# Cross-attention and channel mixing on 8 cores: denser loads, plain fp32 products in place of split ones, scores by key, and a new order of instructions

## The chip, the cores and the metric

The kernel runs on the 8 NeuronCores of one Trainium2 chip. Each core has five engines that take their own instruction streams: PE (TensorE, matrix products), DVE (VectorE), ACT (ScalarE), POOL (GpSimd) and SP (SyncE, which issues transfers here). The cores do not talk to each other. The metric is the device time of the slowest core.

## The reference

32 batches of 256 tokens with 256 features attend to 77 context rows each; then a gated channel-mixing block follows. Both have a residual.

```python
# per batch; x 256x256, ctx 77x256
n = layernorm(x)
xp, yp = relu(n @ W.T + b), relu(ctx @ W.T + b)
att = softmax(where(mask, -inf, xp @ yp.T))
x = x + att @ ctx
n = layernorm(x)
prev = shift_down_one_token(n)
xr, xk = mu_r * n + (1 - mu_r) * prev, mu_k * n + (1 - mu_k) * prev
r = sigmoid(xr @ W_r.T)
x = x + r * (square(relu(xk @ W_k.T)) @ W_v.T)
```

## The kernel before

Each core owns four batches, `b` = 0 to 3, of two tiles of 128 tokens each. All waits are semaphores written by hand, and the order of each engine's stream is the order of the calls at the end of its block. Nothing is scheduled automatically; an engine that waits holds up all that stands behind it.

SP issues 15 loads in one row: W of the projection, then for each batch the feature-major copy `xT` and the token-major copy `x` (256 KB each), the context in both layouts (`y`, `yT`), W once more in its own layout (`w_nat`, for row sums), and the three weights of the second block. In DRAM `x_tok` is [128, 8, 256], so the two tiles of a batch are 2 KB pieces at a pitch of 8 KB. `xT` and the weights lie densely.

Stage 1, the projection of x. The layer norm is not applied first. PE multiplies W by the raw `xT`, and adds mean and bias afterwards: xp = relu(W x - mean * rowsum(W) + std * b), with 1/std put into the scale of the exponential. Mean and std come from `bn_stats` on DVE and a `pow` on POOL; they are split into fp32r parts, turned by `transpose_ms` into `ms_rows` (6 rows), and `add_mean_bias` adds the product of `wb_rows` and `ms_rows`.

A product in "three passes" splits both operands in a high part (rounded to fp32r) and a low part (the difference), and sums high x high, high x low and low x high. `project_x` does so with the parts HH, LH and HL, `project_y` likewise, and `parts3` for key, r and value products. High parts are casts on ACT or DVE, low parts are differences on POOL or DVE (`inputs_low`, `weight_low`, `mix_low`, `value_low`). Key products of batches 0, 2 and 3 (`PLAIN_K`) are single fp32 products of unsplit operands.

Stage 2, attention. `scores` puts tokens on the partitions (128 x 77 a tile) and first multiplies a row of ones by a mask row. DVE takes the greatest score (`greatest`, `scale_greatest`), ACT the exponential with its sum, PE turns the probabilities, ACT copies them, `attend` multiplies by `y`, and `residual1` on DVE gives `x1`.

Stage 3, channel mixing. Statistics of `x1`, `spread2` (pow on POOL), `norm2`, `transpose_z` on PE; ACT scales by mu (`scale_z`), DVE adds the token before (`add_before`); `channel_k`, relu, square; `channel_r`, tanh; `channel_kv`; then `gate`, `residual2` and the store. PE starts with ten products of zeros.

Of the kernel before, what the change touches and what calls it, by code (L numbers as in the profile page):

```python
# [11 lines left out]
P = 128  # L23
BATCHES, L, D, K = 32, 256, 256, 77
# [7 lines left out]
ROWS = 6  # L32
PAD = 96


PLAIN_K, PLAIN_R = (0, 2, 3), ()
SPLIT_NORM = (0, 2)
WARM = 10


def build_program():
# [5 lines left out]
    x_tok = dram("x_tok", [P, T, D])  # L47
# [5 lines left out]
    w_rows = dram("w_rows", [P, C, D])  # L53
    mask = dram("mask", [1, NB * K], U8)
    out = dram("out", [P, T, D], kind="ExternalOutput")

    es = ExitStack()
    with es:  # L58
# [39 lines left out]
        x1 = sb("x1", [P, T, D])  # L98

        xn2 = sb("xn2", [P, T, D])  # L100
        shift2 = sb("shift2", [P, T])
        R_, K_ = 0, 1
        mix = [sb("mix_r", [P, NB, C, L]), sb("mix_k", [P, NB, C, L])]
        mix_hi = [sb("mix_r_hi", [P, NB, C, L], F32R), sb("mix_k_hi", [P, NB, C, L], F32R)]
        mix_lo = [sb("mix_r_lo", [P, NB, C, L], F32R), sb("mix_k_lo", [P, NB, C, L], F32R)]
        k_relu = x[:, :, :].rearrange("p t d -> p (t d)").rearrange("p (b c l) -> p b c l", b=NB, c=C)
        k_act = sb("k_act", [P, NB, C, L])
        k_hi, k_lo = sb("k_hi", [P, NB, C, L], F32R), sb("k_lo", [P, NB, C, L], F32R)
        th = sb("th", [P, T, D])
        gated = xp[:, :, :].rearrange("p c n -> p (c n)").rearrange("p (t d) -> p t d", t=T)  # L110


        bank = [es.enter_context(nc.psum_tensor(f"bank{i}", [P, 512], F32)) for i in range(8)]

# [3 lines left out]
        u_bank = [bank[0], bank[1], bank[2], bank[3]]  # L118
        yp_bank = [bank[4], bank[5]]
        wb_bank, ms_bank = bank[6], [bank[7], bank[6], bank[7], bank[6]]  # L120
        sc_bank = [bank[4], bank[5], bank[4], bank[5]]
        probT_bank = [bank[0], bank[1], bank[2], bank[3]]
        attn_bank = [bank[0], bank[1], bank[2], bank[3]]
        zT_bank = [bank[7], bank[6], bank[7], bank[6]]
        k_bank = [bank[4], bank[5], bank[4], bank[5]]
        r_bank = [bank[0], bank[2], bank[0], bank[2]]
        kv_bank = [[bank[1]] * TB, [bank[3]] * TB, [bank[1]] * TB, [bank[3], bank[7]]]


        w_nat_loaded = sem("w_nat_loaded")  # L130
        w_loaded = [sem(f"w_loaded{m}") for m in range(4)]
        xT_loaded = [sem(f"xT_loaded{a}") for a in range(NB)]
        x_loaded = [sem(f"x_loaded{a}") for a in range(NB)]
        y_loaded, yT_loaded = sem("y_loaded"), sem("yT_loaded")
        cols_loaded, mask_loaded, stored = sem("cols_loaded"), sem("mask_loaded"), sem("stored")
        ident_ready, zeros_ready, table_loaded = sem("ident_ready"), sem("zeros_ready"), sem("table_loaded")
        exponents_ready, ones_ready = sem("exponents_ready"), sem("ones_ready")
        pad_ready, mask_ready = sem("pad_ready"), sem("mask_ready")

        warmed, wbT_done, msT_done = sem("warmed"), sem("wbT_done"), sem("msT_done")  # L140
        u_done, yp_done, sc_done = sem("u_done"), sem("yp_done"), sem("sc_done")
        probT_done, attn_done, zT_done = sem("probT_done"), sem("attn_done"), sem("zT_done")
        k_done, r_done, kv_done = sem("k_done"), sem("r_done"), sem("kv_done")

        w_hi_ready = [sem(f"w_hi_ready{m}") for m in range(4)]
        w_lo_ready = [sem(f"w_lo_ready{m}") for m in range(4)]
        xT_hi_ready = [sem(f"xT_hi_ready{b}") for b in range(NB)]
        xT_lo_ready = [sem(f"xT_lo_ready{b}") for b in range(NB)]
        yT_hi_ready, yT_lo_ready = sem("yT_hi_ready"), sem("yT_lo_ready")

        wb_ready, wb_hi_ready, wb_parts_ready, wb_rows_ready = (
# [16 lines left out]
        def by_batch(name):  # L168
            return [[sem(f"{name.format(kind)}{b}") for b in range(NB)] for kind in "rk"]
# [8 lines left out]
        def tiles(b):  # L178
            return slice(TB * b, TB * b + TB)
# [774 lines left out]
```

## Time and profile before

| what | value |
|---|---|
| median of 3 runs | 67.47 us (67.16 to 67.88) |
| the profiled execution: span of its slowest core, 6 | 65.1 us |
| around the span, against the median | 2.4 us |
| spans of the eight cores | 59.7 to 65.1 us |
| busy: PE, weight loads of PE, DVE, ACT, POOL | 53.1, 43.9, 42.1, 30.3, 31.3 us |
| read from HBM, written | 4.04, 1.05 MB |

An engine's busy time is its share of the slowest core's span. The profile names tiles without their numbers, so `bank` is any PSUM bank, and `xp` also stands for `gated`, which shares its memory.

### The profile page before, as it was taken

Reading aid. Unit: us, or ns where it says so; the run is one execution under the profiler, and the core shown is the slowest. Engines: PE = TensorE matmul, PEld = TensorE weight load, DVE = VectorE, ACT = ScalarE, POOL = GpSimd, SP = SyncE. Lnnn points to the kernel's source line nnn. Section 1 sums busy time; section 2 is a strip of 40 time slices with the busy share of each in tenths; the row PEclk is TensorE's granted clock in tenths of the full one; section 3 lists DMA queues with packets and bytes.
Section 4 is the critical chain, followed back from the end, with each engine's and each line's share of the span. In section 5 each row is a group of like instructions: output and inputs, shape, how many; then the busy total and the mean of one; then the engine's idle time right before and its main releaser. Section 6 shows DMA issues by size and latency. Waiting matters only on the chain.

```text
span 65.1 us, 1301 instructions; the slowest of 8 cores (59.7 to 65.1 us)
## 1 busy us (share of the span) xinstructions
PE 53.1 (82%) x303; PEld 43.9 (67%) x304; DVE 42.1 (65%) x121; ACT 30.3 (47%) x76; POOL 31.3 (48%) x51
## 2 busy tenths in 40 slices
PE   0999914999589999998999999997979999994000
PEld 0334904988378899685896789995859899983000
DVE  2320337033888389999849918989695999998400
ACT  0912073346115365036959907965929569600000
POOL 4959248904329887562200770887910525207000
PEclk9999998569999999999655579999999999999955
DMA  0678889899960000000000000000000000044491
GB/s 0 174 244 117 244 227 110 160 351 266 341 237 20 10 0 5 0 0 5 0 0 0 0 0 0 10 0 5 0 0 0 0 0 0 0 161 161 154 152 26
DMA packets 2895, 5.17 MB, mean 80 GB/s; under 512 B 379, under 2 KB 635, under 8 KB 2888
## 3 DMA queue, kind: packets, MB, share of 16 engines
q1 hardware_dynamic: 2824, 5.09, 30.3%
q8 instruction: 3, 0.05, 0.3%
q14 instruction: 4, 0.03, 0.2%
q0 software_dynamic: 64, 0.00, 0.1%
HBM read 4.04 MB, written 1.05 MB: 78 GB/s over the span
## 4 chain that ended last, share of the span: by engine, by line
PE 46%; DMA 17%; DVE 9%; issue 8%; SPq 6%; POOL 4%; DVEq 2%; ACT 1%; POOLq 0%; ACTq 0%
DMA x<-x_tok 17%; PE bank L825 11%; PE bank L778 7%; PE bank L711 5%; PE bank L713 4%; PE bank L712 4%; PE bank L794 4%; PE bank L808 3%; PE bank L741 3%; POOL rstd L254 3%; DVE xn L556 2%; DVE x L535 2%; PE bank L776 1%; DVEq L58 1%; PE bank L786 1%
## 5 line engine op out<-in xcount | busy, mean ns | idle before, releaser
L270 POOL TENSOR_TENSOR mix_r_lo<-mix_r,mix_r_hi 128x512 fp32r<-128x512 f32 x3 | 3.8, 1275 | 10.2 <-ACT mix_r_hi L387 5.4
L485 DVE BATCH_NORM_STATS2 bn<-x 128x6 f32<-128x256 f32 x8 | 3.0, 418 | 7.2 <-DMA x<-x_tok 7.1
L825 PE MATMUL bank<-mix_k,w 128*128 128x256 f32 x24 | 7.2, 464 | 0.1
L825 PEld LDWEIGHTS bank<-mix_k,w 128*128 128x128 f32 x24 | 5.5, 237 | 1.3 <-issue 0.4
L778 PE MATMUL bank<-yp,xp 128*128 128x77 f32 x32 | 6.2, 323 | 0.0
L869 PE MATMUL bank<-zeros 128*128 128x512 bf16 x10 | 4.4, 626 | 1.7 <-POOL zeros L211 1.7
L236 POOL TENSOR_TENSOR mv<-ve,half 128x2 f32<-128x2 f32 x4 | 3.0, 739 | 4.6 <-DVE ve L496 4.6
L778 PEld LDWEIGHTS bank<-yp,xp 128*128 128x128 f32 x32 | 4.9, 218 | 0.4
L382 ACT ACTIVATE mix_k<-bank,cols 128x256 f32<-128x256 f32 x8 | 3.4, 471 | 3.2 <-PE bank L808 3.2
L225 POOL TENSOR_TENSOR xT_lo<-xT,xT_hi 128x512 fp32r<-128x512 f32 x3 | 3.8, 1270 | 2.1 <-DVE ve L496 2.1
L276 POOL TENSOR_TENSOR k_lo<-k_act,k_hi 128x512 fp32r<-128x512 f32 x3 | 3.9, 1297 | 1.9 <-DVE k_act L580 1.9
L711 PE MATMUL bank<-w_hi,mix_r_hi 128*128 128x256 f32 x16 | 4.8, 298 | 0.0
L711 PE MATMUL bank<-w_hi,k_hi 128*128 128x256 f32 x16 | 4.7, 294 | 0.0
L280 POOL TENSOR_TENSOR w_lo<-w,w_hi 128x512 fp32r<-128x512 f32 x3 | 4.2, 1397 | 0.9 <-DVE w_hi L471 0.9
L535 DVE SCALAR_TENSOR_TENSOR x<-bank,inv_sum,x 128x256 f32<-128x256 f32 x8 | 3.5, 472 | 1.7 <-PE bank L794 1.7
L713 PE MATMUL bank<-w_hi,k_lo 128*128 128x256 f32 x16 | 4.5, 281 | 0.0
L712 PE MATMUL bank<-w_lo,k_hi 128*128 128x256 f32 x16 | 4.5, 281 | 0.0
L713 PE MATMUL bank<-w_hi,mix_r_lo 128*128 128x256 f32 x16 | 4.5, 280 | 0.0
L712 PE MATMUL bank<-w_lo,mix_r_hi 128*128 128x256 f32 x16 | 4.5, 280 | 0.0
L556 DVE TENSOR_SCALAR xn<-x,mv,rstd 128x256 f32<-128x256 f32 x6 | 3.9, 679 | 0.8 <-POOL rstd L254 0.7
L254 POOL TENSOR_TENSOR rstd<-ve,neg_half 128x2 f32<-128x2 f32 x4 | 3.1, 784 | 2.6 <-DVE ve L551 2.6
L349 ACT ACTIVATE xp<-bank 128x512 f32<-128x512 f32 x4 | 2.4, 593 | 4.2 <-PE bank L748 4.2
(110 smaller groups left out, 149.5 us busy)
## 6 DMA issues: line engine op xcount, KB each, us to landing
w<-w_in SPq DMA_DIRECT2D x4, 256.0 KB, 10.3
xT<-x_feat SPq DMA_DIRECT2D x4, 256.0 KB, 9.2
x<-x_tok SPq DMA_DIRECT2D x4, 256.0 KB, 10.7
out<-xp SPq DMA_DIRECT2D x3, 256.0 KB, 3.5
yT<-y_feat SPq DMA_DIRECT2D x1, 308.0 KB, 7.0
y<-y_tok SPq DMA_DIRECT2D x1, 308.0 KB
w_nat<-w_rows SPq DMA_DIRECT2D x1, 256.0 KB, 6.0
out<-xp SPq DMA_DIRECT2D x2, 128.0 KB, 3.5
```

The costliest lines, as they stand in the source:

```text
L225: pool.tensor_tensor(xT_lo[:, b], xT[:, b], xT_hi[:, b].bitcast(F32), ALU.subtract).then_inc(xT_lo_ready[b], 1)
L254: pool.tensor_tensor(rstd2[:, q], ve2[:, q], neg_half[:, q], ALU.pow).then_inc(rstd2_ready, 1)
L276: pool.tensor_tensor(k_lo[:, b], k_act[:, b], k_hi[:, b].bitcast(F32), ALU.subtract).then_inc(k_lo_ready[b], 1)
L280: pool.tensor_tensor(w_lo[:, m], w[:, m], w_hi[:, m].bitcast(F32), ALU.subtract).then_inc(w_lo_ready[m], 1)
L535: dve.scalar_tensor_tensor(x1[:, g, :], by_tile(attn_bank[b])[:, g % TB, :], inv_sum[:, g:g + 1], x[:, g, :], ALU.mult, ALU.add).then_inc( ...
L556: dve.tensor_scalar(xn2[:, g, :], x1[:, g, :], mv2[:, g, 0:1], rstd2[:, g:g + 1], ALU.subtract, ALU.mult).then_inc(xn2_ready[g], 1)
L711: pe.matmul(o, st_hi(c), mv_hi(c), start=(c == 0), stop=False)
L712: pe.matmul(o, st_hi(c), mv_lo(c), start=False, stop=False)
L713: i = pe.matmul(o, st_lo(c), mv_hi(c), start=False, stop=(c == chunks - 1))
L778: i = pe.matmul(o, xp[:, c, b * L + t * P:b * L + (t + 1) * P], yp[:, c, b * K:(b + 1) * K], start=False, stop=(c == C - 1))
L825: i = pe.matmul(o, w[:, WK, c, q], mix[K_][:, b, c], start=(c == 0), stop=(c == C - 1))
L869: i = pe.matmul(bank[0][:, :], zeros[:, 0:P], zeros[:, :], start=True, stop=True)
```

## The change

The kernel is rewritten with the same stages.

- Loads: `x_tok` and `out` become [4, 128, 2, 256], so a batch is one dense piece of 256 KB. `w_nat` is gone. The two small loads are issued by ACT instead of POOL.
- Products: x, y, key and r products are all single fp32 products of unsplit operands. The value product keeps its three passes. Only the high and low parts of `W_v` and of the squared keys remain.
- Row sums of W: two products of a matrix of minus ones with W, and two that place the bias, replace sums on ACT. The parts of mean and std stand in rows 0, 32 and 64 of 128-row tiles; the mean and bias product has 128 rows.
- Scores: keys on the partitions (77 x 256), the mask is a per-partition bias when the scores are copied out, and PE turns them into the old layout.
- PE starts with 6 products of zeros. The orders of all engines are new, and the zeroing products ahead of `project_x` go.

```diff
-PLAIN_K, PLAIN_R = (0, 2, 3), ()
-SPLIT_NORM = (0, 2)
-WARM = 10
...
+WARM = 6
+SPLIT_R, SPLIT_V = False, True
...
-    x_tok = dram("x_tok", [P, T, D])
+    x_tok = dram("x_tok", [NB, P, TB, D])
...
-            sp.dma_start(x[:, tiles(0)], x_tok[:, tiles(0)]).then_inc(x_loaded[0], 16)
-            sp.dma_start(w_nat[:, :, :], w_rows).then_inc(w_nat_loaded, 16)
...
+            load(x[:, tiles(0)], x_tok[0], x_loaded[0])
+            load(yT[:, :, :], y_feat, yT_loaded)
...
-            def inputs_low(b):
-                pool.wait_ge(xT_hi_ready[b], 1)
-                pool.tensor_tensor(xT_lo[:, b], xT[:, b], xT_hi[:, b].bitcast(F32), ALU.subtract).then_inc(xT_lo_ready[b], 1)
...
+            def mask_sT(b):
+                act.wait_ge(mask_ready, 1)
+                act.wait_ge(attend1[b], SCORED)
+                act.activation(sT[:, b, :], sT_bank[b][0:K, 0:L], ACT.Identity,
+                               bias=mask_col[:, b:b + 1]).then_inc(attend1[b], 1)
...
+            def parts_high(b):
+                q = tiles(b)
+                parts = ms_parts[:, q, :].rearrange("p t (j r) -> p t j r", r=32)
+                dve.wait_ge(ms_pad_ready, 1)
+                dve.wait_ge(norm1[b], STD1)
+                dve.tensor_copy(parts[:, :, 0:3:2, 0:2].bitcast(F32R),
+                                mv1[:, q, :].unsqueeze(2).broadcast_to([P, TB, 2, 2])).then_inc(norm1[b], 1)
+
+            def parts_low(b):
+                q = tiles(b)
+                parts = ms_parts[:, q, :].rearrange("p t (j r) -> p t j r", r=32)
+                dve.wait_ge(norm1[b], HIGH1)
+                dve.tensor_tensor(parts[:, :, 1, 0:2], mv1[:, q, :], parts[:, :, 0, 0:2],
+                                  ALU.subtract).then_inc(norm1[b], 1)
...
+            def weight_sums():
+                pe.wait_ge(minus_ones_ready, 2)
+                pe.wait_ge(w_loaded[XP], 16)
+                for c in range(C):
+                    pe.matmul(wb_bank[:, 0:D], minus_ones[:, :], w[:, XP, c], start=(c == 0), stop=False)
+
+            def bias_rows():
                 pe.wait_ge(ident_ready, 2)
+                pe.wait_ge(bias_parts_ready, 2)
+                for c in range(C):
+                    i = pe.matmul(wb_bank[:, c * P:(c + 1) * P], bias_parts[:, c, :], ident[:, :], start=False, stop=(c == C - 1))
+                i.then_inc(wb_done, 1)
...
+            def project_x(b):
+                pe.wait_ge(w_loaded[XP], 16)
+                pe.wait_ge(xT_loaded[b], 16)
+                for c in range(C):
+                    for e in range(C):
+                        pe.matmul(u_bank[b][:, part(e)], w[:, XP, c, e * P:(e + 1) * P], xT[:, b, c],
+                                  start=(c == 0 and e == 0), stop=False)
...
+            def scores(b):
+                for e in range(C):
+                    pe.wait_ge(yp_ready[e], 1)
+                pe.wait_ge(attend1[b], RECTIFIED)
+                for c in range(C):
+                    i = pe.matmul(sT_bank[b][0:K, 0:L], yp[:, c, b * K:(b + 1) * K], xp[:, b, c],
+                                  start=(c == 0), stop=(c == C - 1))
+                i.then_inc(attend1[b], 1)
+
+            def transpose_scores(b):
+                pe.wait_ge(attend1[b], MASKED)
                 for t in range(TB):
+                    i = pe.transpose(s_bank[b][:, t * K:(t + 1) * K], sT[:, b, t * P:(t + 1) * P], ident[0:K, 0:K])
+                i.then_inc(attend1[b], 1)
...
+            def channel_r(b):
+                if SPLIT_R:
+                    pe.wait_ge(w_lo_ready[WR], 1)
+                    pe.wait_ge(mix_ready[R_][b], MIX_LO)
                 else:
                     pe.wait_ge(w_loaded[WR], 16)
+                    pe.wait_ge(mix_ready[R_][b], MIXED)
                 for t in range(TB):
                     o, q = by_tile(r_bank[b])[:, t, :], slice(t * P, (t + 1) * P)
+                    if SPLIT_R:
+                        i = parts3(o, lambda c: mix_hi[:, b, c, q], lambda c: mix_lo[:, b, c, q],
+                                   lambda c: w_hi[:, WR, c], lambda c: w_lo[:, WR, c])
+                    else:
                         for c in range(C):
                             i = pe.matmul(o, mix[R_][:, b, c, q], w[:, WR, c], start=(c == 0), stop=(c == C - 1))
+                i.then_inc(gates[b], 1)
...
-                        i = parts3(o, lambda c: mix_hi[R_][:, b, c, q], lambda c: mix_lo[R_][:, b, c, q],
...
```

PE, from the start of the program to the first scores, before. `bank0` to `bank3` hold the projections of batches 0 to 3.

```order
L869 MATMUL bank0<-zeros 128x512 x10
L736 MATMUL bank0<-zeros 128x512
L741 MATMUL bank0<-xT_hi,w_hi 128x256 x4
L741 MATMUL bank0<-xT_hi,w_lo 128x256 x4
L741 MATMUL bank0<-xT_lo,w_hi 128x256 x4
L758 MATMUL bank4<-yT_hi,w_hi 128x308 x2
L758 MATMUL bank5<-yT_hi,w_hi 128x308 x2
L720 MATMUL bank6<-ident,wb_parts 96x128 x2
```

PE, the same place of the program after the change. `bank1`, `bank3` and `bank2` hold the projections of batches 0, 1 and 2.

```order
L801 MATMUL bank1<-zeros 128x512 x6
L685 MATMUL bank0<-w,minus_ones 128x256 x2
L707 MATMUL bank1<-xT,w 128x256 x4
L691 MATMUL bank0<-ident,bias_parts 128x128 x2
L698 MATMUL bank2<-yT,w 128x308 x2
L707 MATMUL bank3<-xT,w 128x256 x4
L714 MATMUL bank2<-ident,ms_parts 128x128 x2
L698 MATMUL bank0<-yT,w 128x308 x2
L721 MATMUL bank1<-ms_rows,wb_rows 128x256 x2
```

The first projection needs nothing but its two loads, and the second one moved ahead of the mean row of batch 0.

DVE, around the first `add_before`, before the change. `bank7` and `bank6` hold the turned norms of batches 0 and 1.

```order
L556 TENSOR_SCALAR xn2<-x1,mv2,rstd2 128x256 x2
L501 RECIPROCAL rstd1<-mv1 128x2
L516 TENSOR_REDUCE neg_max<-bank5 128x2
L565 SCALAR_TENSOR_TENSOR mix_k<-bank7,rest_mu,mix_k 128x255 x2
L524 TENSOR_TENSOR exp_bias<-neg_max,rstd1 128x2
```

DVE, the same place after the change. `bank5` and `bank0` hold the two feature halves of the turned norms of batch 0, `bank2` the attention result of batch 1.

```order
L494 SCALAR_TENSOR_TENSOR x1<-bank2,inv_sum,x 128x256
L500 BN_STATS bn2<-x1 128x6 x2
L482 RECIPROCAL inv_sum<-prob_sum 128x2
L505 BN_AGGR mv2<-bn2 128x2 x2
L508 TENSOR_SCALAR ve2<-mv2 128x2
L519 SCALAR_TENSOR_TENSOR mix_k<-bank5,rest_mu,mix_k 128x255
L519 SCALAR_TENSOR_TENSOR mix_r<-bank5,rest_mu,mix_r 128x255
L513 TENSOR_SCALAR xn2<-x1,mv2,rstd2 128x256 x2
L519 SCALAR_TENSOR_TENSOR mix_k<-bank0,rest_mu,mix_k 128x255
```

The two `mix_k` steps of batch 0 no longer stand together: the norms of batch 1 moved between them, and all maxima of stage 2 ahead of them.

## Rows read from the trace of the kernel before

**Rows 1.** Span and mean granted clock of two cores.

```profile
core 0: 59.7 us, clock 0.968
...
core 6: 65.1 us, clock 0.897
```

**Rows 2.** Part 1 of the page: busy us, share of the span, instructions.

```profile
PE 53.1 (82%) x303; PEld 43.9 (67%) x304; DVE 42.1 (65%) x121; ACT 30.3 (47%) x76; POOL 31.3 (48%) x51
```

**Rows 3.** Chain that ended last, core 6: start us, us, what.

```profile
5.11 11.29 DMA x<-x_tok
...
18.34 0.60 PE bank L778 x4
18.93 0.14 PE bank L776
...
23.07 0.22 PE bank L728 x2
...
23.50 0.47 PE bank L741 x4
...
34.71 3.62 PE bank L825 x8
...
49.95 3.45 PE bank L825 x16
...
59.19 0.13 PE bank L713
```

**Rows 4.** Timeline of core 6, first five us: start, us, engine, line, operation.

```profile
1.74 4.42 PE L869 MATMUL bank<-zeros 128*128 128x512 bf16 x10 [1.74 <-POOL zeros L211]
...
3.81 0.43 DVE L471 CAST w_hi<-w 128x512 fp32r<-128x512 f32 x1 [1.60 <-DMA w<-w_in]
...
4.60 0.63 ACT L327 ACTIVATE xT_hi<-xT 128x512 fp32r<-128x512 f32 x1 [1.43 <-DMA xT<-x_feat]
```

**Rows 5.** Stretches of core 6: length, engines' busy us, PEclk, DMA share, GB/s.

```profile
4.50:7.50 3.00, 3.00 (x11) 1.89 (x10) 0.00 (x0) 0.63 (x1) 2.38 (x2) 1.00 0.87 147
7.50:10.50 3.00, 0.90 (x8) 0.70 (x6) 1.67 (x6) 1.31 (x7) 1.18 (x3) 1.00 0.89 219
10.50:13.50 3.00, 2.88 (x13) 2.78 (x13) 0.80 (x1) 1.00 (x2) 2.41 (x5) 0.54 0.91 177
13.50:19.00 5.50, 4.58 (x29) 3.62 (x27) 3.46 (x16) 2.27 (x5) 1.21 (x4) 0.94 0.99 313
```

**Rows 6.** First x load (L188), issued at 2.0 us, on core 6.

```profile
DMA to landing us min/median/max: 5.5/5.5/5.5
```

**Rows 7.** The same load, issued at 2.0 us, on core 1.

```profile
DMA to landing us min/median/max: 8.3/8.3/8.3
```

**Rows 8.** Two stretches of core 6; columns as in rows 5.

```profile
27.50:31.00 3.50, 3.17 (x22) 2.40 (x21) 3.20 (x12) 1.70 (x4) 1.63 (x4) 1.00 0.01 2
31.00:37.50 6.50, 6.41 (x23) 5.24 (x24) 5.20 (x17) 5.54 (x18) 1.63 (x2) 0.52 0.00 0
```

**Rows 9.** The second of these stretches on core 0.

```profile
31.00:37.50 6.50, 6.17 (x37) 5.41 (x37) 6.21 (x20) 5.91 (x18) 3.81 (x3) 1.00 0.01 3
```

**Rows 10.** Groups by line, core 6: count, busy us, mean ns, idle before.

```profile
L556 DVE TENSOR_SCALAR xn<-x,mv,rstd 128x256 f32<-128x256 f32 x6 | 3.9, 679 | 0.8 <-POOL rstd L254 0.7
...
L276 POOL TENSOR_TENSOR k_lo<-k_act,k_hi 128x512 fp32r<-128x512 f32 x3 | 3.9, 1297 | 1.9 <-DVE k_act L580 1.9
```

**Rows 11.** Timeline of core 6 from 45 us: `scale_z` and `add_before`.

```profile
45.70 0.84 ACT L382 ACTIVATE mix_k<-bank,cols 128x256 f32<-128x256 f32 x2 [0.88 <-PE bank L808]
...
47.72 0.86 DVE L565 SCALAR_TENSOR_TENSOR mix_k<-bank,rest_mu,mix_k 128x255 f32<-128x255 f32 x2
```

**Rows 12.** Chain that ended last, core 0: the first key product.

```profile
31.95 1.97 PE bank L825 x8
```

**Rows 13.** Timeline of core 6, the end.

```profile
59.75 1.12 DVE L602 TENSOR_TENSOR xp<-th,x 128x256 f32<-128x256 f32 x2
60.76 0.87 SPq L206 DMA_DIRECT2D out<-xp  x2
```

More of the change, by code:

```diff
@@ L125, in build_program @@
[L125 to L135, printed above, removed]
@@ L697, in _ @@
-            for t in range(TB):
-                residual2(1, t)
-            for t in range(TB):
-                gate(2, t)
-            gate(3, 0)
-            gate(3, 1)
-            residual2(3, 0)
-            residual2(3, 1)
+            residual1(0, 1)
+            stats2(0, 0)
+            stats2(0, 1)
+            moments2(0)
+            greatest(2)
+            invert_sum(1)
+            scale_greatest(2)
+            greatest(3)
+            scale_greatest(3)
+            norm2(0, 0)
@@ new lines, in _ @@
+            norm2(0, 1)
+            residual1(1, 0)
+            invert_sum(2)
+            residual1(1, 1)
+            stats2(1, 0)
+            stats2(1, 1)
+            invert_sum(3)
+            moments2(1)
+            add_before(0, 0, K_)
+            add_before(0, 0, R_)
+            norm2(1, 0)
+            norm2(1, 1)
+            add_before(0, 1, K_)
+            residual1(2, 0)
+            add_before(0, 1, R_)
+            residual1(2, 1)
+            stats2(2, 0)
+            stats2(2, 1)
@@ new lines, in _ @@
+            add_before(1, 0, K_)
+            moments2(2)
+            add_before(1, 1, K_)
+            residual1(3, 0)
+            norm2(2, 0)
+            stats2(3, 0)
+            residual1(3, 1)
+            add_before(1, 0, R_)
+            stats2(3, 1)
+            norm2(2, 1)
+            add_before(1, 1, R_)
+            moments2(3)
+            norm2(3, 0)
+            add_before(2, 0, K_)
+            norm2(3, 1)
+            add_before(2, 1, K_)
+            add_before(2, 0, R_)
+            gate(0)
@@ L706, in _, with free @@
+            add_before(2, 1, R_)
+            add_before(3, 0, K_)
+            add_before(3, 1, K_)
+            add_before(3, 0, R_)
+            add_before(3, 1, R_)
+            value_low(2)
+            relu_k(3)
+            square_k(3)
+            value_low(3)
+            gate(1)
+            gate(2)
+            residual2(1)
+            residual2(2)
+            gate_last(0)
+            gate_last(1)
+            residual2_last(1)
         @block.tensor
         def _(pe):
-            def parts3(o, st_hi, st_lo, mv_hi, mv_lo, chunks=C):
-                for c in range(chunks):
+            def free(*readers):
+                for done, count in readers:
+                    pe.wait_ge(done, count)
```

1077 lines of the change are left out of this document (502 added, 575 removed).

## The prediction

> **What bounds the kernel now.** I read the spans of the cores first, because the metric is the slowest core: core 0 needs 59.7 us and core 6 65.1 us for the same instructions [rows 1]. The profiled execution's span is 65.1 us, the median of the runs 67.47 us, so 2.4 us lie around the span; I add them at the end. One measurement of this kernel cannot tell a change under about 1% (0.7 us) from none.
>
> Then the totals. PE is busy 82% of the span and DVE 65% [rows 2]; neither alone explains 65 us, so the question is what they wait for. The chain of core 6 shows two regimes. Up to 16.4 us it is one load, the third piece of x, 11.29 us from its issue to its landing [rows 3]. After that it is nearly all PE, broken by short excursions to DVE and POOL. The start shows the same from the other side: the W of the x projection has landed by 3.8 us and the first xT by 4.6 us, but PE still runs ten warm-up products until about 6 us, since both operands must first be split in a high and a low part [rows 4].
>
> The loads are slow where they matter. Core 6 moves 147, 219 and 177 GB/s in the three stretches from 4.5 to 13.5 us, with the DMA engines 87 to 91% busy, and 313 GB/s afterwards [rows 5]. The first x tile, issued at 2.0 us, takes 5.5 us on core 6 [rows 6] and 8.3 us on core 1 [rows 7]. On core 6 PE was busy only 0.90 of 3.00 us from 7.5 to 10.5 us, and in the next stretch the granted clock is 0.54, mostly the 1.2 GHz level [rows 5]. That is a second loss behind the wait.
>
> A third loss is core 6's own: from 31.0 to 37.5 us its granted clock is 0.52, just after a stretch in which PE had small gaps [rows 8], while core 0 keeps 1.00 there and gets 37 products through instead of 23 [rows 9]. It is about 3 us, and one core of eight had it.
>
> **The prices.** At the 2.4 GHz level a 128x256 product in three fp32r passes costs 3 x 0.1175 = 0.353 us (four passes in 0.47 us), and a plain one 2 x 0.2156 = 0.431 us: the trace records each plain product as two, sixteen in 3.45 us [rows 3]. So plain costs PE 0.078 us more per product. At 1.2 GHz a plain product costs 0.905 us (eight records in 3.62 us) [rows 3].
>
> The Trainium skill, "FP8 and Floating Point Precision", section TensorE Precision Notes, puts a true fp32 product at four passes. By its ratio of 4 to 3 a plain product would cost 0.47 us, and my PE sum for the 32 converted x and r products, four k and four y products would be some 1.5 us higher. The measured rows go before it; the sum stands on 0.431.
>
> **PE's work, part by part, at full clock.**
> - x projections: 16 products go from 0.353 to 0.431, and four zeroing products go, each as wide as two 256-column passes (0.23): 6.5 to 6.9 us, +0.4.
> - y projections: the same ratio, 308 columns wide, four of them: 1.7 to 2.1, +0.4.
> - W sums and bias rows on PE: two plain 256-column and two plain 128-column products, 0.86 + 0.43, less two transposes of 0.11 [rows 3]: +1.1.
> - Scores: now per batch four products (0.60 us for two of them) and two mask products (0.14 each), 1.48 us [rows 3]. After, two products of 256 columns, 0.86, and two short transposes, bounded by the 0.11 of a 128-column one: 1.08. Four batches: -1.6.
> - r: 16 products, 5.6 to 6.9: +1.3. k: only batch 1 was split: +0.3. Value product unchanged in 12 fp32r passes a batch, 5.6.
>
> Together +1.9: about 40.1 to 42.0 us. **On PE alone the change is a loss.** What it buys is elsewhere:
> - The splits vanish: no high or low part of xT, yT, mix, W of x, k, r. On POOL such a difference of 512 columns costs about 1.3 us [rows 10]; thirteen become two (k_lo of batches 0 and 1). DVE and ACT drop their casts. DVE's own count barely falls, by my sum 42 to 40 us, because it takes over the statistics' parts and a relu; but its norm2 rows average 679 ns [rows 10] where an undisturbed one is 0.4 us, and those long ones stood beside POOL's work. I count that as 1 to 2 us less on DVE.
> - PE starts real work after 6 warm-up products, at 1.7 + 6 x 0.44 = 4.35 us instead of 6.0 [rows 4].
> - One load of 256 KB (w_nat) is gone: 256 KB / 313 GB/s = 0.8 us for everything behind it.
> - x is dense. If its pieces then come at 313 GB/s, the 1.63 MB that needed 9.0 us (4.5 to 13.5) need 5.2: 3.8 us. With w_nat the last loads come 4.6 us earlier. The bounds are 0.8 and 4.6; against the upper one stands that x pieces 2 and 3, strided just as much, came in the fast stretch [rows 5]. I take 3 us as the middle, with x0 at 6 and yT at about 7.
>
> **Where the new order puts the ends.** I walk the critical engines with these prices and 0.1 to 0.25 us for each change of engine.
> - W sums and x projection 0 run from 4.35, half of it at 1.2 GHz: to 8.6. Bias rows, y half 0, x projection 1: to 11.8. DVE turns W's sums (9.2 to 10.1) and then the statistics of batch 0 (11.0), which has its mean row at 12.9.
> - PE: y half 1, mean row 0, x projection 2 to 15.1; scores 0 to 16.2; transposes and mean row 1; scores turned at 17.2; x projection 3 to 19.0; scores 1 to 20.9; attend 0, scores 2 and 3 to 24.2. Up to here PE hardly waits. The loads have slack of 2 us or more.
> - Then it is latency. Batch 3's turned scores at 25.1, the maxima on DVE behind stats and moments of batch 0 (26.3), exponentials at 28.1 in ACT's row, copies at 29.0, attend 2 and 3 to 30.5.
> - channel_k(0) needs four scale_z behind those copies on ACT (to 30.7, 0.42 us each [rows 11]) and add_before(0, 1, K_) on DVE, which now stands behind residual1, stats2 and moments2 of batch 1 and norm2(1, ...): 32.1. **channel_k(0) starts at 32.2**, with 1.7 us of PE idle ahead of it.
>
> Before, that point was 34.7 on core 6 [rows 3] and 31.9 on core 0 [rows 12]. After it: k 6.9 + r 6.9 + value 5.6 + transposes 0.9 = 20.3 us of PE. DVE has 18.5 us left in the same time (16 add_before less three, at 0.43 each [rows 11], the norms, residuals and gates), so it nearly keeps PE's pace but does not set it. I find gaps of 1 us (norm2(3, 0) waits for POOL's pow, which stands behind a k_lo of 1.3 us; mix_k of batch 2 comes just in time). PE ends at 53.5, where core 6 now ends at 59.3 [rows 3].
>
> Tail: last gate, last residual (1.12 us for two), store issue at 60.76, end 65.1: 5.8 us now [rows 13]. After, the same chain with POOL taking one half of the residual: 5.5.
>
> **Sum: 32.2 + 21.3 + 5.5 = 59.0 us.** That is a typical core. The slowest of eight sees the latest x; where the spread was 5.4 us I allow 1.0. Span 60.0, plus 2.4: **62.4 us**, 5.1 under the median.
>
> **Rivals.**
> - *The walk is too careful* (0.10): the early half clock is shorter and DVE gains its 2 us where it is late. Then channel_k(0) starts at 30.5, and the time is 60.3. For it speaks that no core shows PE idle for long once x is there; against it, the 1.7 us of idle are latency, which prices do not shrink.
> - *Dense x brings nothing* (0.17): the slow early loads are not the stride. For it: pieces 2 and 3 at 313 GB/s. Then x0 lands at 7.5 to 10.3, batch 0's row comes 2 us later on half of the cores, and PE waits: 64.5.
> - *The half clock in the middle* (0.13): the idle at 30.5 to 32.2 sits where core 6's clock fell, and plain products double in absolute time. One such stretch is priced by [rows 8, 9]: 6.5 us at 0.52 lose about 3.1. Time 65.5.
> - *Slower* (0.06): the same mechanism twice, since PE meets a second thin place at 37 to 41 us, with waits for norm2 and mix between short transposes. It decides from 4.4 us of loss, so 9 us of the key and r products at 1.2 GHz. Two stretches of 6.5 us give 62.4 + 6.2 = 68.6. Seven of eight cores at 1.00 after 16 us speak against it.
> - *The plain products cost more than I count* belongs in the upper part of the forecast: 40 products at 0.47 instead of 0.431 are 1.6 us, 64.0.
>
> **How the numbers follow.** The forecast itself has 0.54 (61.0 to 64.0). The rest goes to the rivals: 0.10 below, 0.17 at 64.5, 0.13 at 65.5, 0.06 at 68.6. A range of 59.8 to 65.8 holds all but the slow rival and the edges, about 8 in 10 once my summing error of 1 to 2 us is allowed for. Faster by over 1% means under 66.8: all but the slow rival and part of the half-clock one, 0.88. Within 1%: 0.06. Slower: 0.06.
>
> **What would show it.** Right: x0 lands by 6.5 us on all cores and the load spread shrinks; real PE products from 4.4 us with no idle of 2 us at 8 to 10; channel_k(0) at about 32; PE's last product about 53.5 and no POOL row but pows between 5 and 34 us. Wrong: x0 still at 7.5 or later; clock at 0.5 beyond 12 us; DVE over 95% busy with PE idle over 3 us after 32 us, which would make DVE the bound and my 21.3 too small; or a tail over 6 us.

## The result and the profile after

| | us |
|---|---|
| changed kernel, median of 4 runs | 63.88 (63.70 to 64.11) |
| kernel before, beside it, median of 4 | 67.34 (67.16 to 67.88) |
| ratio of the two | 0.951, 95% interval 0.940 to 0.962 |
| profiled execution, and its span | 63.93, 62.4 (core 0) |
| forecast | 62.4, range 59.8 to 65.8 |

Faster, by about 3.3 to 3.5 us, where 5.1 were forecast. The span was forecast at 60.0 and was 62.4; around it lay 1.5 us where 2.4 were taken. The ratio leaves out two runs in which the cores of only one die were slowed, and counts the profiled one, in which cores of both were; the medians below are over all runs and stand with their ranges.

The spans of the eight cores come first again:

```profile
core: us from the first to the last instruction, mean granted TensorE clock
core 0: 62.4 us, clock 0.847
core 1: 61.6 us, clock 0.848
core 2: 60.1 us, clock 0.990
core 3: 58.8 us, clock 0.993
core 4: 57.5 us, clock 1.000
core 5: 58.0 us, clock 1.000
core 6: 61.6 us, clock 0.846
core 7: 62.2 us, clock 0.844
```

Cores 0 and 1, and 6 and 7, have a mean clock near 0.85 and are the four slow ones. The profile of before shows no such pair; there each slow core had a stretch of its own near half clock [rows 1, 8]. The totals and the clock over the span, core 0 (parts 1 and 2 of the page; compare [rows 2]):

```profile
PE 55.7 (89%) x246; PEld 43.4 (70%) x246; DVE 37.2 (60%) x119; ACT 26.6 (43%) x64; POOL 11.6 (19%) x23
...
PEclk9999999988888888888888888888888888888887
```

PE is busy 89% of the span here, and 87% on core 4, which kept its clock; DVE has fallen to 37.2 us and POOL from 31.3 to 11.6. From slice 9 the clock digit is 8 to the end: not short dips to the 1.2 GHz level, but one lasting value. Here are stretches of core 0 (columns as in rows 5, PEclk third from the right):

```profile
4.50:7.50 3.00, 2.77 (x7) 1.79 (x8) 0.71 (x4) 0.00 (x0) 0.00 (x0) 1.00 0.69 198
...
13.50:19.00 5.50, 5.21 (x25) 3.99 (x24) 3.16 (x16) 2.28 (x5) 1.21 (x2) 0.81 0.46 158
19.00:34.00 15.00, 14.00 (x64) 9.91 (x62) 10.06 (x38) 9.38 (x30) 1.55 (x3) 0.81 0.01 2
34.00:59.00 25.00, 24.72 (x122) 21.69 (x120) 17.05 (x42) 12.96 (x26) 5.60 (x6) 0.81 0.09 32
```

and the same three on core 4, which has the forecast's clock:

```profile
13.50:19.00 5.50, 5.03 (x26) 3.77 (x25) 3.71 (x20) 2.32 (x8) 1.38 (x2) 1.00 0.46 162
19.00:34.00 15.00, 13.32 (x67) 9.21 (x66) 11.04 (x39) 10.23 (x34) 1.38 (x2) 1.00 0.01 2
34.00:59.00 25.00, 19.93 (x115) 17.40 (x113) 16.02 (x39) 11.31 (x23) 5.94 (x6) 0.97 0.12 43
```

What it costs can be read off the chains. Core 0, the parts that answer to [rows 3]:

```profile
6.54 2.36 PE bank L707 x8
...
10.39 1.73 PE bank L707 x8
...
34.25 2.29 PE bank L764 x8
36.55 2.10 PE bank L782 x8
...
59.38 0.43 DVE th L554
59.90 0.43 DVE gated L564
```

Core 4:

```profile
32.58 1.95 PE bank L764 x8
34.52 1.73 PE bank L782 x8
...
54.47 0.43 DVE th L554
55.00 0.42 DVE gated L564
```

Eight records of plain products take 1.73 us on core 4 (0.216 each, as in the forecast) and on core 0 in the projection from 10.4 to 12.1 us; from then on they take 2.10 on core 0. The first eight, at 6.54, took 2.36, which the part on the forecast comes back to. channel_k(0) starts at 34.25 against 32.58, and from there to the last use of PE's result (L554) it is 25.1 us against 21.9. The 0.81 is worth 4 to 5 us on a core: spans of 61.6 to 62.4 against 57.5 and 58.0 on cores 4 and 5, which also had early data.

The tail shrank further than forecast. The end of core 0 on its timeline, then the time from the last issue (L176) to its landing:

```profile
56.49 0.34 SPq L170 DMA_DIRECT2D out<-gated  x1
...
57.09 0.33 SPq L172 DMA_DIRECT2D out<-gated  x1
...
59.41 0.33 SPq L174 DMA_DIRECT2D out<-gated  x1
...
60.40 0.33 SPq L176 DMA_DIRECT2D out<-gated  x1
```

```profile
DMA to landing us min/median/max: 1.7/1.7/1.7
```

The last PE product ends at 59.3, so the tail is 3.1 us. In the kernel before, three stores were issued within 0.9 us and the two last ones took 3.5 us to land:

```profile
DMA to landing us min/median/max: 3.4/3.5/3.5
```

Now batches 1 and 2 have left at 56.5 and 57.1 and the last two stores stand one us apart. Layout and spacing changed at once here; the experiments take them apart.

### The profile page after: what moved, and what is told of

Read it like the earlier page. It is cut to its first block, busy times and chain, and to the rows that moved or that the text cites. A ratio compares the mean times of both kernels' runs of the same rounds, so it can differ in the third digit from the quotient of the medians.

```text
span 62.4 us, 1181 instructions; the slowest of 8 cores (57.5 to 62.4 us)
## 1 busy us (share of the span) xinstructions
PE 55.7 (89%) x246; PEld 43.4 (70%) x246; DVE 37.2 (60%) x119; ACT 26.6 (43%) x64; POOL 11.6 (19%) x23
## 4 chain that ended last, share of the span: by engine, by line
PE 80%; DMA 8%; issue 3%; DVE 2%; ACT 1%; SPq 1%; DVEq 0%; ACTq 0%
PE bank L764 14%; PE bank L707 14%; PE bank L782 13%; DMA xT<-x_feat 8%; PE bank L749 8%; PE bank L730 7%; PE bank L676 4%; PE bank L698 4%; PE bank L678 3%; PE bank L677 3%; PE bank L756 3%; PE bank L721 2%; PE bank L742 1%; PE bank L737 1%; PE bank L714 1%
## 5 line engine op out<-in xcount | busy, mean ns | idle before, releaser
L782 PE MATMUL bank<-w,mix_r 128*128 128x256 f32 x32 | 9.1, 436 | 0.0
L707 PE MATMUL bank<-xT,w 128*128 128x256 f32 x32 | 8.9, 426 | 0.2 <-DMA xT<-x_feat 0.2
L707 PEld LDWEIGHTS bank<-xT,w 128*128 128x128 f32 x32 | 6.6, 217 | 2.0 <-issue 0.9
L782 PEld LDWEIGHTS bank<-w,mix_r 128*128 128x128 f32 x32 | 6.9, 222 | 1.1
L202 POOL TENSOR_TENSOR rstd<-ve,minus_half 128x2 f32<-128x2 f32 x4 | 2.8, 690 | 17.6 <-DVE ve L508 17.6
L749 PE MATMUL bank<-y,probT 77*128 77x256 f32 x16 | 5.1, 450 | 0.5 <-ACT probT L278 0.4
L730 PE MATMUL bank<-xp,yp 128*77 128x256 f32 x16 | 5.0, 441 | 0.1
L519 DVE SCALAR_TENSOR_TENSOR mix_k<-bank,rest_mu,mix_k 128x255 f32<-128x255 f32 x8 | 3.9, 481 | 1.8 <-ACT mix_k L292 1.3
L749 PEld LDWEIGHTS bank<-y,probT 77*128 77x128 f32 x16 | 3.1, 219 | 1.5 <-issue 1.1
L676 PEld LDWEIGHTS bank<-w_hi,k_hi 128*128 128x128 f32 x16 | 3.5, 220 | 0.6 <-issue 0.5
```

The lines of the kernel that those rows point to most:

```text
L519: dve.scalar_tensor_tensor(mix[i][:, b, c, 1:L], z_bank[b][c][:, 0:L - 1], rest_mu[:, i, c:c + 1], mix[i][:, b, c, 1:L], ALU.mult, ALU.add ...
L676: pe.matmul(o, st_hi(c), mv_hi(c), start=(c == 0), stop=False)
L707: pe.matmul(u_bank[b][:, part(e)], w[:, XP, c, e * P:(e + 1) * P], xT[:, b, c], start=(c == 0 and e == 0), stop=False)
L730: i = pe.matmul(sT_bank[b][0:K, 0:L], yp[:, c, b * K:(b + 1) * K], xp[:, b, c], start=(c == 0), stop=(c == C - 1))
L749: i = pe.matmul(by_tile(attn_bank[b])[:, t, :], probT[:, TB * b + t, :], y[:, b, :], start=True, stop=True)
L782: i = pe.matmul(o, mix[R_][:, b, c, q], w[:, WR, c], start=(c == 0), stop=(c == C - 1))
```

## The experiments

Twelve kernels in three batches; the kernels of one batch ran on one chip, each batch on another one, none on the chip of the result. The kernel before gave 67.55, 67.43 and 67.57 us there (65.5 to 68.5), so its time hardly depends on the chip. The theories are those of the recorded expectations.

**Batch 1. e1_strided**: the changed kernel, layouts undone.

```diff
-    x_tok = dram("x_tok", [NB, P, TB, D])
+    x_tok = dram("x_tok", [P, T, D])
...
-            load(x[:, tiles(0)], x_tok[0], x_loaded[0])
+            load(x[:, tiles(0)], x_tok[:, tiles(0)], x_loaded[0])
...
-            sp.dma_start(out[0], gated[:, tiles(0)]).then_inc(stored, 16)
+            sp.dma_start(out[:, tiles(0)], gated[:, tiles(0)]).then_inc(stored, 16)
```

> The changed kernel with only the DRAM layouts of x_tok and out put back (2 KB pieces at 8 KB pitch). Theory A, the dense layout is worth about 3 us at the loads and part of the 2.5 us by which the tail shrank (5.8 to 3.1 us): x0 lands at 7.5 us on one core of a pair and near 10 us on the other, the tail from the last matmul is 5 us or more, and the time is 66 to 68 us. Theory B, the stride costs nothing and the shorter tail comes from stores that no longer queue: tail stays at 3 to 3.5 us, time 63.5 to 64.3 us.

63.17 us (61.88 to 63.35), lower than either theory said. Theory A had the loads right (batch 0's statistics start at 6.7 to 7.2 on one core of a pair and 9.3 to 11.0 on the other) and the tail wrong: it is 3.2 to 4.2 us, not 5. So the rewriting without the layouts already gives 4.4 us by the medians.

**e2_before_dense**: the kernel before, with only the layouts changed.

```diff
-            sp.dma_start(x[:, tiles(0)], x_tok[:, tiles(0)]).then_inc(x_loaded[0], 16)
+            sp.dma_start(x[:, tiles(0)], x_tok[0]).then_inc(x_loaded[0], 16)
...
-                sp.dma_start(out[:, tiles(b)], gated[:, tiles(b)]).then_inc(stored, 16)
+                sp.dma_start(out[b], gated[:, tiles(b)]).then_inc(stored, 16)
```

> The kernel before with only the dense layouts of x_tok and out. Theory A: the mirror of the run above, the x tiles land 2 to 3 us earlier, the tail falls from 5.8 to under 4.5 us, time 64 to 65.5 us. Theory B: 67.0 to 67.7 us, and the whole gain belongs to the products and the order.

62.99 us (61.79 to 63.73), below theory A's 64 to 65.5. The layouts without the rewriting give 4.6 us. By the medians each half alone brings more than the 3.5 us that the whole brought on the chip of the result: that is what had to be explained.

**e3_split_r**: the changed kernel with the r product back in three fp32r passes.

```diff
-SPLIT_R, SPLIT_V = False, True
+SPLIT_R, SPLIT_V = True, True
...
+            mix_high(0)
...
+            mix_low(0)
```

> The changed kernel with the r product back in three fp32r passes, its high parts on DVE, its low parts on POOL (the last on DVE). Theory A, PE is the bound and its sum decides: 16 products at 0.353 instead of 0.431 us save 1.3 us of PE (1.5 at a granted clock of 0.81), time 62.3 to 62.8 us. Theory B, DVE and the latency of the splits decide: four casts and a difference more on DVE, 2.3 us, and channel_r waits for them: 65 to 66 us. Theory C, plain fp32 products are what brings the granted clock to 0.81: with a third of them gone fewer cores fall to 0.81 and the slowest core needs 59 to 60.5 us.

67.47 us (65.96 to 68.02), slower than any other variant, though by the forecast's prices its PE work is 1.3 us less. Three of its four runs had cores at a mean clock of 0.82 to 0.85, so fewer plain products did not keep that away (theory C). The 65.96 is the one without; it is 4.8 us above the median of the changed kernel's runs without it, 61.2 (below). Core 1 of the profiled run, PE's timeline around the four r products:

```profile
35.22 1.97 PE L774 MATMUL bank<-mix_k,w 128*128 128x256 f32 x8
...
40.45 0.36 PE L686 MATMUL bank<-w_hi,mix_r_hi 128*128 128x256 f32 x1 [3.27 <-POOL mix_r_lo L210]
...
45.78 0.36 PE L686 MATMUL bank<-w_hi,mix_r_hi 128*128 128x256 f32 x1 [0.83 <-POOL mix_r_lo L210]
...
51.65 0.36 PE L686 MATMUL bank<-w_hi,mix_r_hi 128*128 128x256 f32 x1 [1.10 <-POOL mix_r_lo L210]
```

and DVE's norm2 in its groups by line, beside the same group of the changed kernel (core 4) in a second fence:

```profile
L517 DVE TENSOR_SCALAR xn<-x,mv,rstd 128x256 f32<-128x256 f32 x8 | 4.8, 622 | 1.0 <-POOL rstd L202 0.9
```

```profile
L513 DVE TENSOR_SCALAR xn<-x,mv,rstd 128x256 f32<-128x256 f32 x8 | 3.1, 408 | 1.0 <-POOL rstd L202 0.9
```

PE waits 5.2 us in three places for `mix_r_lo`, and norm2 is half as long again (622 against 408 ns) with POOL's differences beside it. From channel_k(0) to PE's end it takes 26.0 us, on the other cores 26 to 28, against 21.8 on core 4 of the changed kernel. In this order, then, plain r products save the way around over DVE and POOL, some 4 us. That is the price of splits put into an order made without them, not of splits as such: the kernel before has the splits of r and needs 22.9 to 23.0 us for the same part on seven of its eight cores (e8 comes back to this).

**e4_plain_v**: the value product plain as well.

```diff
-SPLIT_R, SPLIT_V = False, True
+SPLIT_R, SPLIT_V = False, False
...
-            value_low(0)
```

> The changed kernel with the value product plain too, without the high and low parts of W_v and of the squared keys. Theory A, PE's sum decides: 16 products cost 0.078 us more each, 1.25 us at full clock and 1.5 us at 0.81, time 65.1 to 65.5 us. Theory B, the chain relu, square, high, low ahead of the value product decides: it gets some 2 us shorter, time 62.5 us. Theory C, plain products bring the 0.81: as A, with 0.81 on more cores or from earlier on.

65.73 us (64.27 to 66.63). In the profiled run all clocks are 0.99 to 1.00; channel_k(0) to PE's end takes 23.2 us, 1.4 more than with three passes; 16 products at 0.078 would be 1.25. The slowest core there (62.7 of 58.2 to 62.7) is one whose PE waited 2.1 us for its first xT and whose batch 0 statistics start at 10.0. Here the sum over PE decides (theory A), as the forecast's prices say. The other three runs (65.46 to 66.63) had pairs of cores at 0.84 to 0.85, as often as in the result, so sixteen more plain products did not bring more of it.

**Batch 2. e5_same**: the changed kernel itself, on this chip.

> The changed kernel itself again, on the chip and in the rounds of the next three. Both theories need its figure there: its first profile had four cores, 0 and 1, 6 and 7, at a granted clock of 0.81 from 16 us on, with spans of 61.6 to 62.4 us, and four at 1.00 with 57.5 to 60.1 us. If 0.81 is a property of this kernel, at least half of the runs show a pair of cores with a mean clock of 0.84 to 0.85, and the time is 63.5 to 64.2 us; if it was that chip's, the runs without it give 60 to 61.5 us.

61.60 us (59.65 to 63.45), 5.8 under the kernel before. In none of 6 runs did a core fall to 0.85: the lowest mean clock of a core was 0.968. So the 4 to 5 us of the result's profile are not in the instructions alone. The range is wide all the same, and the profiled run (61.98) shows one reason: on cores 1, 2 and 6 PE waited 1.7 to 2.1 us for its first xT, and on cores 1 and 2 a stretch at the 1.2 GHz level followed. Core 1:

```profile
5.00:12.00 7.00, 4.94 (x17) 3.90 (x16) 1.50 (x7) 0.00 (x0) 0.70 (x1) 0.76 0.82 247
```

channel_k(0) starts at 32.2 to 35.5 on its cores. Contiguous loads too can come late on one core of a pair.

**e6_strided_x**: only x at its old pitch, out dense.

```diff
-            load(x[:, tiles(0)], x_tok[0], x_loaded[0])
+            load(x[:, tiles(0)], x_tok[:, tiles(0)], x_loaded[0])
...
-            load(x[:, tiles(3)], x_tok[3], x_loaded[3])
+            load(x[:, tiles(3)], x_tok[:, tiles(3)], x_loaded[3])
```

> The changed kernel with only the loads of x strided again (stores stay dense). With loads and stores both strided no core of four runs fell to 0.84. Theory D: cores of a pair share memory, and where both get x at the same moment their PEs run in step and the pair falls to 0.81; strided, one core's first x comes 3 us later, so the pair is out of step: no 0.84 in any run, 61.5 to 63 us, not slower than dense. Theory E: that was chance; 0.84 comes as often as in the dense kernel, and the later loads cost 0.5 to 2 us on top, 64 to 66 us.

62.79 us (62.52 to 63.61), ratio 0.940 (0.930 to 0.950). By the medians dense x is worth 1.2 us in the new order, but e5's range overlaps this one; e7 gives a sharper figure. No core was at 0.85, as theory D said, but e5 had none on this chip either, so this run does not test it; its "not slower than dense" did not hold.

**e7_strided_x0**: only batch 0's x at the old pitch.

```diff
+    x_pitch = dram("x_pitch", [P, T, D])
...
-            load(x[:, tiles(0)], x_tok[0], x_loaded[0])
+            load(x[:, tiles(0)], x_pitch[:, tiles(0)], x_loaded[0])
```

> The changed kernel with only batch 0's x read at the 8 KB pitch. Theory D: one strided tile is enough to put the cores of a pair out of step, and the rest of the loads is fast: no 0.84, 60.5 to 62.5 us, the best of the three. Theory E: as the changed kernel, plus up to 2 us.

60.94 us (60.62 to 61.90), ratio 0.911 (0.905 to 0.916): no cost that these runs can tell. Against it e6, with the other three pieces strided too, is 1.9 us slower, and its fastest run (62.52) is slower than the slowest here. A single strided piece does no harm; it is the row of them that does.

**e8_before_dense_plain**: the kernel before, dense, and all key and r products plain, in its old order.

```diff
-PLAIN_K, PLAIN_R = (0, 2, 3), ()
+PLAIN_K, PLAIN_R = (0, 1, 2, 3), (0, 1, 2, 3)
...
-            mix_low(0, R_)
```

> The kernel before with dense x and out, and in addition all key and r products plain, their splits and those of their weights left out; x and y products still in three passes, and the old order. The dense layouts alone gave 62.99 us where the kernel before had 67.55. Theory A, PE's sum decides: 20 products at 0.078 us more cost 1.6 us, 64.5 us. Theory B, the splits on DVE, ACT and POOL and the waits on them decide: 61 to 62 us.

62.58 us (61.98 to 64.73), ratio 0.934 (0.904 to 0.964), against 62.99 and 62.72 with the splits on other chips: no difference that these runs can tell, and between the two theories. From channel_k(0) to PE's end it takes 23.0 to 23.4 us in the profiled run, where e2 has 22.9 to 23.5. In the old order, dropping the splits of k and r brings nothing that the plain products don't take back on PE.

**Batch 3**: the two halves and the whole on one chip. **e9_same_again** is the changed kernel, **e10_strided_again** has the edit of e1, **e11_before_dense_again** that of e2, **e12_pitch_x0_again** that of e7.

> The changed kernel, nothing edited, in one call with three others so that the share of the layouts can be read on one chip. Theory A (the layout's gain and the rewriting's gain overlap: each alone takes some 4.5 us, both together about 6): ratio to the kernel before 0.91 to 0.93, 61 to 63 us. Theory B (they add): 0.87, 58.5 us. Theory D (cores of a pair at a granted clock of 0.81): 63 to 65 us if the 0.81 comes, on pairs of neighbouring cores and for the whole middle of the run.

> The changed kernel with x_tok and out back at 8 KB pitch. Theory A: 1 to 2 us slower than e9_same_again, 62.5 to 64 us, ratio 0.93 to 0.95. Theory B: 4 to 5 us slower. Theory D also expects that this kernel keeps out of 0.81, since the two cores of a pair then start 2 to 3 us apart: then it is faster than e9_same_again on a chip where that one has the 0.81.

> The kernel before with dense x_tok and out alone. Theory A: about 4.5 us faster than the kernel before, 62.5 to 63.5 us, ratio 0.93 to 0.94, and within 2 us of e9_same_again. Theory B: the same 4.5 us, and then 4 us or more slower than e9_same_again.

> The changed kernel with only batch 0's x at 8 KB pitch, which gave 60.94 us against 61.6 for the unedited one. If that was the pitch (the two cores of a pair ask for x0 apart in time, so the loads behind it come sooner): 0.5 to 1 us faster than e9_same_again. If it was chance: within 0.5 us of it. Theory D: as fast or slower than e9_same_again only if it too shows 0.81.

| batch 3 | us, median (range) | cores at a mean clock of 0.84 to 0.85 |
|---|---|---|
| before | 67.57 (66.46 to 68.10) | none |
| e11: layouts only | 62.72 (61.69 to 62.93) | none in 6 runs |
| e10: rewriting only | 62.98 (62.72 to 63.45) | none in 7 runs |
| e9: both | 62.77 (59.68 to 63.74) | 0 and 1; 2 and 3; 6 and 7, in 3 of 6 runs |
| e12: both, x0 strided | 61.48 (60.88 to 62.90) | none in 6 runs |

The halves bring 4.85 and 4.6 us. Added they would give 58.1; e9's three runs without the 0.81 are 59.68, 60.82 and 62.20, with it 63.34 to 63.74. So the halves overlap (theory A), and on top the 0.81 takes back some 3 us of the time (theory D). With e5's six runs, nine runs of the undisturbed whole have a median of 61.2 and none is under 59.65. e12 is 1.3 us under e9's median, but not under e9's runs without the 0.81 (median 60.82), so no gain from a strided x0 is shown.

**Why they overlap.** The same stretches as in [rows 5], in e10, on core 0:

```profile
4.50:7.50 3.00, 3.00 (x9) 2.31 (x9) 0.43 (x2) 0.00 (x0) 0.00 (x0) 1.00 0.96 212
7.50:10.50 3.00, 3.00 (x17) 2.54 (x16) 1.97 (x9) 0.43 (x1) 0.71 (x1) 1.00 0.88 108
```

and on its neighbour, core 1:

```profile
4.50:7.50 3.00, 3.00 (x11) 2.47 (x11) 0.27 (x3) 0.00 (x0) 0.00 (x0) 1.00 0.65 66
7.50:10.50 3.00, 0.95 (x7) 0.71 (x5) 0.75 (x2) 0.00 (x0) 0.00 (x0) 1.00 0.84 226
```

The strided pieces do not slow both cores of a pair at once: one gets 212 GB/s and the other 66, then they change places. So it is in every pair of e10: batch 0's statistics start at 7.1 and 9.7, 6.5 and 9.2, 7.5 and 9.6, 6.9 and 9.5 us. In e11 all eight cores have x0 4.4 to 6.1 us after its issue, where cores 6 and 1 of before had 5.5 and 8.3 [rows 6, 7].

It would be a plain explanation that the new order no longer needs x early, since PE has W sums, bias rows and y products to do without it. The late cores of e10 say otherwise. Core 1 above was busy 0.95 of 3.00 us from 7.5 to 10.5 us, and core 2 idled as well and then went to the 1.2 GHz level, as core 6 did before [rows 5]:

```profile
7.50:10.50 3.00, 0.59 (x5) 0.40 (x3) 1.11 (x6) 0.00 (x0) 0.00 (x0) 1.00 0.95 266
13.00:14.00 1.00, 1.00 (x4) 0.72 (x4) 0.84 (x3) 0.00 (x0) 0.00 (x0) 0.50 0.99 193
```

Where the halves overlap is seen by stages. Each figure is the median of the eight cores of one profiled run, in us; "before" is the run of the rows.

| | channel_k(0) starts | from there to PE's end | tail | span |
|---|---|---|---|---|
| before | 34.6 | 23.0 | 5.5 | 63.2 |
| e11: layouts only | 31.7 | 23.0 | 4.1 | 58.8 |
| e10: rewriting only | 34.9 | 21.8 | 3.7 | 60.4 |
| e9: both | 32.7 | 21.8 | 3.2 | 57.7 |

Up to channel_k(0) only the layouts gain: 3.0 us in the old order and 2.2 in the new one, and the rewriting gains nothing in either. In the middle only the rewriting gains, 1.1 us. In the tail each repairs part of the same thing: the last two stores land 2.4 to 3.7 us after their issue before, 1.9 to 2.2 in e11 (dense, stores close together), 1.9 to 2.8 in e10 (strided, stores spaced) and 1.7 to 2.0 in e9 (both). Half of the overlap is thus in the tail and half ahead of channel_k(0), where e9 stands 1.0 us behind e11 (so do e5's 33.7 behind e2's 32.6, from other chips); why, no run shows.

**The 0.81.** By the mean clock of the cores (0.82 to 0.85 on both cores of a pair) it was seen, over all batches, in 12 of 24 runs of kernels with all of x dense and the new order (the result's 3 of 4, e3 3 of 4, e4 3 of 4, e5 0 of 6, e9 3 of 6), in none of 29 with x or x0 strided (e1, e6, e7, e10, e12), in none of 16 of the old order made dense (e2, e8, e11; one run of e2 had 0.88 and 0.91 on cores 6 and 7, which without its profile cannot be told from half-clock stretches). It always took both cores of a pair. Here is what PE did before it fell, in the result's run, from 5 to 12 us (clock still 1.00) and in the 14th us, core 0:

```profile
5.00:12.00 7.00, 6.78 (x29) 5.19 (x28) 3.35 (x14) 0.52 (x1) 0.71 (x1) 1.00 0.93 275
13.00:14.00 1.00, 1.00 (x7) 0.77 (x6) 0.90 (x5) 0.27 (x1) 0.09 (x1) 0.81 1.02 313
```

and core 2, which kept its clock:

```profile
5.00:12.00 7.00, 5.16 (x16) 3.69 (x16) 1.34 (x6) 0.00 (x0) 0.71 (x1) 1.00 0.92 274
13.00:14.00 1.00, 1.00 (x6) 0.89 (x5) 0.89 (x5) 0.52 (x1) 0.00 (x0) 1.00 0.97 291
```

Busy time of PE from 5 to 12 us was 6.78 and 7.00 on cores 0 and 1, 6.94 and 6.77 on 6 and 7 (both pairs fell between 12 and 13 us), 5.16 and 5.64 on 2 and 3, 6.70 and 6.02 on 4 and 5 (neither fell). In e10 it was 7.00 beside 4.26, 4.32 beside 6.93, 5.07 beside 6.87, 7.00 beside 3.95: with strided x one of each pair waits. That fits a pair that falls when both its cores start nearly without a pause. It is not the whole condition, for in e9's profiled run cores 2 and 3 did that too and kept 1.00 from end to end; core 3:

```profile
5.00:12.00 7.00, 7.00 (x30) 5.53 (x30) 3.69 (x16) 0.52 (x1) 0.70 (x2) 1.00 0.94 285
13.00:14.00 1.00, 1.00 (x7) 0.90 (x6) 0.74 (x4) 0.94 (x2) 0.00 (x0) 1.00 0.95 295
```

and no run of e5's chip fell. Only one profiled run, the result's, has the 0.81 at all. What else it takes stays open. That strided x keeps it away (theory D) is supported on two chips, where the dense kernels had it in 9 of 14 runs and the strided ones in none of 17; on the third the unedited kernel had none either. It is not shown how, since cores 6 and 7 of e7's profile were busy 6.69 and 7.00 us and did not fall. Of the kernel before, one run of 29 on the other chips had three cores of a die at 0.78 to 0.84, so the new order is not its only cause.

The Trainium skill, "TensorE: Matmul & The Clock Gate", Part 1, describes a limiter that brings a whole die to 13/16 of the clock once three of its cores run dense matmuls. The value agrees (0.81 here, 0.2625 us a record against 0.216). That it takes the whole die does not: cores 2 and 3 kept 1.00 beside 0 and 1, cores 4 and 5 beside 6 and 7.

## Why the forecast was right, and where it was not

The direction and the range held. Of the mechanism, the loads held, in both orders, and so did the small loss on PE. The way over DVE and POOL held in part: the new order is worth 1.1 us from channel_k(0) on, and putting the splits of r back into it costs 4 us, but in the old order dropping them brought nothing (e8). What the forecast counted for PE's earlier start and for `w_nat` is not seen: without the layouts channel_k(0) starts no earlier than before (e10).

That the figure came within 1.5 us of the time is partly luck. Against the forecast core 0 had 2.0 us more up to channel_k(0) and 3.7 more from there to PE's end, 2.4 less in the tail, 0.9 less around the span, and the forecast had 1.0 us of allowance for the slowest core.

- *channel_k(0) at 32.2, then 21.3 to PE's end at 53.5.* Core 4: 32.58, and PE's end 21.8 later at 54.4. In e9, whose eight cores had no 0.81, 32.2 to 33.1 and PE's end at 54.0 to 54.8. The walk was right to 1.3 us for a core at full clock whose first loads are early. Where they are late (core 2; in e5 cores 1 and 2) channel_k(0) starts at 35.0 to 35.5.
- *The slowest core, 1.0 us over a typical one.* This is the step that failed. The forecast had clock losses as half-clock stretches of one core (0.13 for one of them, 65.5 us). What came was a third value, 0.81, on both cores of two pairs for three quarters of the run, 4 to 5 us: channel_k(0) 1.7 us later, the rest 3.2 longer. Without it the profiled slowest core would have been core 2, at 60.1, near the forecast's 60.0. But the allowance was too small without the 0.81 as well: the one run of the result that had none took 64.11 us, the longest of the four, with core 5 at 62.6 us and a mean clock of 0.959 beside cores of 57.3 to 59.1. Over the ten runs of the unedited kernel without the 0.81 (this one, e5's and e9's) the slowest core was 0.3 to 4.6 us over the median core, 2.0 in the middle.
- *x0 by 6.5 us on all cores.* Batch 0's statistics start at 6.9 to 7.8 on six cores, 8.7 and 9.3 on cores 2 and 3. Core 2's PE even waited 1.84 us for the first xT. The layout evened the two cores of a pair in this run (less so in e5), but bytes still come at 122 to 198 GB/s in the stretch from 4.5 to 7.5 us. Channel_k(0) shows it: 35.1 and 33.9 on cores 2 and 3, 32.6 and 33.1 on 4 and 5, none of them at 0.81.
- *Tail 5.5.* It was 3.1. I took the stores' landing from before, 3.5 us, though that row had three stores issued within 0.9 us, at the old pitch; spaced out and contiguous, they land in 1.7, and each of the two alone brings part of that (above). An error of 2.4 us. Core 0 by terms: 34.25 + 25.0 + 3.1 = 62.4, plus 1.5 around. The 2.4 around the span set one execution's span beside the median of others; in the runs on the other chips the kernel before has 1.6 to 1.7.
- *Plain product 0.431 us, three passes 0.353.* Right: 1.73 us for eight records, four products, at full clock, and e4 paid 1.4 us for 16 value products made plain. The four-pass price (0.47) would have made it 1.9. Since 0.431 is four times 0.108, the measurement does not speak against four passes; it says only that they are not to be priced like fp32r passes, at 0.1175 each.
- *POOL's neighbourhood.* Right for this order: norm2 at 408 ns without the differences, 622 with them in e3, and a wait of 5.2 us on PE with them. DVE's busy time fell to 37 us, where 38 to 39 were forecast.
- *Early half clock.* It came, though the granted clock reads 1.00 from 4.5 us on: the durations show it. On cores 1 to 4 the four records of the W sums look like this:

```profile
4.24 1.91 PE L685 MATMUL bank<-w,minus_ones 128*128 128x256 f32 x4
```

  Four records in 1.91 us: on core 0 eight take 1.89 from 10.23 us on. It is the length of the 1.2 GHz level, 0.45 a record [rows 3]. The first projection's eight records took 2.36 us on core 0 and 2.09 on core 4, and ended at 8.9 and 8.0; the forecast had half of it at 1.2 GHz and the end at 8.6. On core 2, behind the wait for xT, they took 3.48 us, from 8.0 to 11.5.
- *The rival "dense x brings nothing" (64.5).* False in both: 4.6 us in the old order (e2, with the stores), and in the new one 1.2 us by the medians of e6 and e5, 1.9 between e6 and e7, for x alone. Up to channel_k(0) the layouts bring 3.0 us in the old order and 2.2 in the new, where the forecast had 3.

## What to carry to other kernels

Two halves of a change can each repair the same wait: before adding their gains, ask which core and which wait each of them removes, and run each half alone, and compare them stage by stage. Take a store's landing time with the stores that were in flight beside it and their layout, not as a constant. Read the clock of the first products from their durations as well as from the granted clock. Allow for the slowest of eight cores from several runs, not from one. A plain fp32 product that costs PE 22% more than three fp32r passes can still be the cheaper one where its operands would have to be split by engines that others wait for (r in the new order); where the splits are off the path (the value product here, r in the old order), it is not.

## What the runs showed of the hardware

- A third clock value, 0.81, on both cores of a pair at once (in the profiled run from between 12 and 13 us to the end, the die's other pair at 1.00), in 12 of 24 runs with all of x dense in the new order. It came in 3 of 4, 3 of 6 and 0 of 6 runs of one and the same kernel on three chips.
- Records under the same granted clock of 1.00 can differ in length by two: four plain records took 1.91 us at 4.24 (cores 1 to 4), eight took 1.89 us at 10.23 (core 0).
- Loads in 2 KB pieces at an 8 KB pitch were shared unevenly in a pair: 212 and 66 GB/s, then 108 and 226. Contiguous pieces came at 134 and 213, then 337 and 281, on the same two cores of e9, but at 244 and 115, then 266 and 303, on those of e5. One piece of four strided did no harm (60.94 us beside 61.60, and 61.48 beside 62.77).
- The last two stores of 128 KB landed in 2.4 to 3.7 us when close together at the 8 KB pitch, in 1.9 to 2.4 when contiguous, in 1.8 to 2.8 when one us apart at the pitch, and in 1.7 to 2.0 when contiguous and one us apart.
